# A different order where the experts begin, and no unread products ahead of the attention outputs' transposes

## The chip, the cores and the metric

The kernel runs on one Trainium2 chip, on all eight cores (two dies of four), as one program. Each core computes two of the 16 images and no data goes between cores. The metric is the device time in microseconds (us) of the slowest core, the median of the runs shown. PE is TensorE, DVE is VectorE, ACT is ScalarE, POOL is GpSimd and SP is the engine that issues the DMAs.

## What is computed

The reference is one forward pass over `x` of 16 x 128 x 32 x 32 (float32), each image being 1024 tokens of 128 channels:

```python
x = x + conv_attention(group_norm(x))           # linear attention, 8 heads of 32
t = tokens(x)
t = t + nsa_blocks(ln(t))                       # what most of the time goes to
t = t + moe(ln(t))                              # 8 experts, top 2, GELU
```

`nsa_blocks` has four attention layers, with a feed-forward part (256 wide, leaky ReLU) after the second and the fourth. Each attention layer adds `o @ Wo`, where `o` is the gated sum of three softmax attentions: over the means of blocks of four keys, over the token's own block and the best other block, and over a window of two tokens. In `moe` every token is routed by its logits, and `out = tokens + sum_e combine[:, e] * (gelu(tokens @ w1[e] + b1[e]) @ w2[e] + b2[e])`.

## The kernel before

After the convolutions (until about 110 us) the attention runs as a pipeline over 16 segments: four layers, two images, and two halves `g` of an image. A segment is 512 tokens, in four tiles of 128. A tile is two units of four heads, so there are 8 units to a segment (`PER`) and 128 in all (`UNITS`). Each engine walks the same loop `for s in range(UNITS + 1)` in an order that is written out by hand, and the engines meet through semaphores only. A unit of the second half (`g` = 1) works on two chunks of keys, one of the first half on one.

On PE, step s does the block scores, the transposes of the exponentials (`e_tok`), the products with the block values, the gather of the unit before through one-hot matrices (L1360, L1365) and the one-hot cumulation (L1423, L1424). Projections of coming segments and the tail of the segment before are placed in the steps by two tables. `TAIL` (L798) puts the tail of segment k into the steps 4 to 7 of segment k + 1: `ot`, the transposes of the attention outputs `o_tok`; `wo`, the product with Wo; and in layers with a feed-forward part `fht`, `ff1` twice and `ff2`. `ot` comes first of all in step 4. It waits for `o_ready`, the four sums of the segment that DVE makes in `add_terms` (L1838, its reduction is L1849). Ahead of that wait stands `keep_warm` (L1306): it issues `WARM[g]` products, 6 for the first half and 10 for the second, of 512 columns in bf16 into the bank that `ot` is to use. Nobody reads them, and the transposes write over them.

DVE's step s makes the one-hot candidates of unit s, the largest score of unit s + 1, then `add_terms`, own-block and window parts, and near its end the products of queries with gathered keys and their sums (L1794, L1800). POOL multiplies values with weights and sums (`weights`, `terms_of`), tile by tile, and makes the layer norms (`norm`, `ffn_norm`), all in one queue.

The experts begin inside the last steps. SP loads their weights (`mw1`, `mw2`, into the buffer of the own-block products) and then the two images' residual rows `x2`, which lie over the queries, the first image's when unit 119 is done with them, the second's at unit 127. DVE adds up the rows of group 0 (512 tokens) and takes their moments in `expert_rows(0)` (L1912), at the end of step 127; POOL makes the reciprocal roots in `row_norm(0)` (L1686), in its tile 62, between `weights` and `terms_of`; DVE normalises in `expert_norm(0)` (L1924), at the end of step 128. From there all engines follow one list, `FINISH` (L954), each doing its part of every entry: `channels` (transposes to channels), `logits`, `route`, `share`, `up` and `gelu`, `down`, `bias`, `add` (DVE adds an expert's output to x2), and `tail` n, the tail of segment 15 in six pieces (0 `ot`, 1 `wo`, 2 `fht`, 3 and 4 `ff1`, 5 `ff2`). Between `wo` and `fht` stands `norm_ffn` on POOL, and `leaky` on DVE stands between `ff1` and `ff2`.

Of the kernel before, what the change touches and what calls it, by code (L numbers as in the profile page):

```python
# [70 lines left out]
def build(nc, x, constants, tri, iota8, nsa_w, ffn_w, conv_wq, conv_wp, conv_wkv, conv_bn,  # L71
          moe_w1, moe_w2, moe_rw, moe_b1, moe_b2, x1_store, out):
    ctx = ExitStack()
    with ctx:
# [16 lines left out]
        identb = sb("identb", [P, P], BF16)  # L91
        maskb = sb("maskb", [P, HC * P], BF16)
# [167 lines left out]
        mw1 = own_flat[:, 0:EXPERTS * C].rearrange("p (e c) -> p e c", e=EXPERTS)  # L260
# [685 lines left out]
        def slots_of(seg):  # L946
# [6 lines left out]

        FINISH = [("channels", 0), ("up", 0, 0), ("up", 0, 1), ("logits", 0), ("gelu", 0, 0), ("gelu", 0, 1),  # L954
                  ("down", 0, 0), ("up", 0, 2), ("tail", 0), ("route", 0), ("tail", 1), ("share", 0), ("down", 0, 1), ("gelu", 0, 2),
                  ("norm_ffn",), ("bias", 0), ("up", 0, 3), ("tail", 2), ("add", 0, 0), ("tail", 3), ("tail", 4), ("gelu", 0, 3),
                  ("down", 0, 2), ("up", 0, 4), ("add", 0, 1), ("leaky",), ("down", 0, 3), ("up", 0, 5), ("gelu", 0, 4),
                  ("add", 0, 2), ("rows", 1), ("add", 0, 3), ("tail", 5), ("gelu", 0, 5), ("norm", 1), ("down", 0, 4), ("up", 0, 6),
                  ("down", 0, 5), ("up", 0, 7), ("add", 0, 4), ("channels", 1), ("gelu", 0, 6), ("logits", 1),
                  ("add", 0, 5), ("gelu", 0, 7), ("down", 0, 6), ("up", 1, 0), ("route", 1), ("gelu", 1, 0), ("down", 0, 7),  # L960
# [45 lines left out]
            eng.wait_ge(vdot_pool, units)  # L1006

        PARTS = 2
        WARM = (6, 10)

        WHOLE_UNITS = (2 * CH, CH)

# [16 lines left out]
        def layers():  # L1029
            with nc.Block() as block:  # L1030
                @block.sync
                def _(sp):

                    loads_and_spills(sp)

                    def next_weights(i):

                        filled(sp, ("wo", GROUPS * i + GROUPS - 1, 0))
                        sp.dma_start(w[:, i % 2], nsa_w[:, (i + 2) % LAYERS, :]).then_inc(w_loaded, 16)
                        sp.wait_ge(w_loaded, 16 * (i + 1))  # L1040

                    for k in range(SEGS):
                        g = k % G

                        evacuated(sp, max([("qk", k, R - 1), ("vg", k, R - 1)], key=X_USE.get))
                        sp.dma_start(kv_prev[1:P, g], kv[0:P - 1, g, R - 1]).then_inc(prev_in, 16)
                        if g:
                            sp.dma_start(kv_prev[0:1, g], kv[P - 1:P, g - 1, R - 1]).then_inc(prev_in, 16)
                        sp.wait_ge(prev_in, 16 * previous_loads(k + 1))
                        if k % GROUPS == 1 and 1 <= k // GROUPS < LAYERS - 1:  # L1050
                            next_weights(k // GROUPS - 1)

                    sp.wait_ge(own_ready, OWN_STEPS * SEGS)
                    sp.dma_start(mw1, moe_w1.rearrange("e d f -> d e f")).then_inc(experts_loaded, 16)
                    sp.dma_start(mw2, moe_w2.rearrange("e f d -> f e d")).then_inc(experts_loaded, 16)

                    sp.wait_ge(x1_spilled, 16 * IMAGES)
                    for b in range(IMAGES):
                        sp.wait_ge(kdot_ready, UNITS - PER * (IMAGES - 1 - b))
                        if b:  # L1060
                            sp.wait_ge(x1_back, 16 * b)
                        sp.dma_start(x2[:, T * b:T * (b + 1)], x1_store[b]).then_inc(x1_back, 16)
                    sp.wait_ge(experts_loaded, 32)
                    sp.wait_ge(x1_back, 16 * IMAGES)
                    for m in range(GROUPS):
                        b, g = divmod(m, G)
                        sp.wait_ge(outt_ready, m + 1)
                        sp.dma_start(out[b, :, g * BANK:(g + 1) * BANK], out_c[:, m * BANK:(m + 1) * BANK]).then_inc(out_stored, 16)
# [164 lines left out]
                def _(pe):  # L1233
# [7 lines left out]
                    def project(key):  # L1241
# [30 lines left out]
                        elif name == "vg":  # L1272

                            last = nc.tensor.matmul(bank[:, 0:HD + 3 * H], hT[:, tile_columns(R * g + n)], cur[:, WV:WV + HD + 3 * H],
                                                    start=True, stop=True)
                        elif name == "ot":
                            if n == 0:
                                keep_warm(bank, WARM[g])
                            pe.wait_ge(o_ready, R * (seg + 1))
                            for r in range(R):  # L1280
                                last = nc.tensor.transpose(bank[:, r * P:(r + 1) * P], o_tok[:, r, n * P:(n + 1) * P], ident)
                        elif name == "wo":
                            evacuated(pe, ("ot", seg, CH - 1))
                            for r in range(R):
                                for a in range(CH):
                                    last = nc.tensor.matmul(bank[:, r * C:(r + 1) * C], oT[:, a, r * P:(r + 1) * P],
                                                            cur[:, WO + a * C:WO + (a + 1) * C], start=(a == 0), stop=(a == CH - 1))
                        elif name == "ff1":
                            evacuated(pe, ("fht", seg, 0))
                            last = nc.tensor.matmul(bank, f_all[:, ffn_of(seg), F1 + n * P:F1 + (n + 1) * P], columns(fht_side(seg)),  # L1290
                                                    start=True, stop=True)
                        elif name == "ff2":

                            pe.wait_ge(leaky_ready, CH * (FFN_SEGS.index(seg) + 1))
                            for r in range(R):
                                for a in range(CH):
                                    last = nc.tensor.matmul(bank[:, r * C:(r + 1) * C], z_buf[:, a, r * P:(r + 1) * P],
                                                            f_all[:, ffn_of(seg), F2 + a * C:F2 + (a + 1) * C],
                                                            start=(a == 0), stop=(a == CH - 1))
                        last.then_inc(x_full, 1)  # L1300

                    def project_all(u, place):
                        for key in jobs_at(u, place):
                            project(key)

                    def keep_warm(bank, count):  # L1306

                        for n in range(count):
                            nc.tensor.matmul(bank, identb[:], maskb[:], start=True, stop=True)

                    def score_pair(u, pair):

# [191 lines left out]
                def _(pool):  # L1504
# [196 lines left out]
                    for tile in range(TILES):  # L1701
# [7 lines left out]
                            own_block_total(seg)  # L1709
                        gate(tile)  # L1710
                        weights(tile)
                        if tile == TILES - 2:
                            row_norm(0)
                        terms_of(tile)
                        if r == 1:
# [40 lines left out]
                def _(dve):  # L1756
# [221 lines left out]
                    for s in range(UNITS + 4):  # L1978
# [46 lines left out]
                        if s % CH == 0 and 2 <= s <= UNITS:  # L2025
                            tile = (s - 2) // CH
                            hide_first(tile)
                            selection_max(tile)
                        if s == UNITS - 1:
                            expert_rows(0)  # L2030
                        if s == UNITS:

                            evacuated(dve, ("e", UNITS - 2, G - 1))
                            expert_norm(0)
# [107 lines left out]
```

## Time and profile before

| | |
|---|---|
| median of 3 runs | 1142.87 us (1142.7 to 1147.39) |
| the profiled execution's own time | 1142.75 us |
| its span on core 7, the slowest | 1141.0 us |
| spans of cores 0 to 7 | 1135.3, 1133.5, 1139.0, 1136.8, 1135.9, 1136.4, 1136.0, 1141.0 us |
| mean granted TensorE clock | 0.970 to 0.980 |
| PE busy | 1056.0 us (93%) |
| DVE, ACT, POOL busy | 875.0, 757.1, 681.2 us (77%, 66%, 60%) |
| chain that ended last | PE 41%, DVE 29%, ACT 15%, POOL 8%, issue 7% |

Between the span and the profiled execution's own time lie 1.75 us. Cores 2 and 7 reach the first segment about 5 us later than the others, so they end last. The granted clock is 1.00 (2.4 GHz) or 0.50 (1.2 GHz); a window's mean between these is a mix. "Idle before" in square brackets tells how long an engine sat idle ahead of an instruction and which one released it. An instruction of PE on float32 shows as several matmuls, so "x8" transposes are four tiles.

### The profile page before, as it was taken

To read this page: it belongs to the slowest core of one execution; us is meant where nothing else is said; L and a number is where in the kernel's file an instruction comes from. 1 tells how busy PE (TensorE), PEld (TensorE's weight loads), DVE (VectorE), ACT (ScalarE), POOL (GpSimd) and SP (SyncE) were. 2 spreads that over 40 slices of the span, in tenths; PEclk is the share of its full clock that TensorE was granted. 3 is DMA by queue.
4 is the path that set the end of the run, shared out by engine and by line. 5 is a ranking of instruction groups with operands and counts; after the bars stand their busy time and mean duration, and the time that the engine had idled before them with its cause. 6 is when DMAs were issued, how large, how long until landed. Compare 5 with 4: busy or idle time off the path is not lost.

```text
span 1141.0 us, 22781 instructions; the slowest of 8 cores (1133.5 to 1141.0 us)
## 1 busy us (share of the span) xinstructions
PE 1056.0 (93%) x7524; PEld 732.4 (64%) x7524; DVE 875.0 (77%) x1801; ACT 757.1 (66%) x2365; POOL 681.2 (60%) x1072
## 2 busy tenths in 40 slices
PE   5988899999999999889998999999999998997898
PEld 2665566766776676666766676577657765665566
DVE  4353878788878887778687887797879786888686
ACT  2345687868686878577766787777777776772243
POOL 2112667586758684958586758684858576765210
PEclk9988999999999999999998999999999998997899
DMA  4000000000000000000000000000000000011000
GB/s 127 1 19 28 1 10 2 11 1 11 1 11 1 29 1 11 1 11 2 11 1 9 22 4 7 9 3 6 5 11 1 7 5 3 9 36 40 1 19 20
DMA packets 8034, 14.53 MB, mean 13 GB/s; under 512 B 1208, under 2 KB 3968, under 8 KB 7792
## 3 DMA queue, kind: packets, MB, share of 16 engines
q1 hardware_dynamic: 7920, 13.08, 3.6%
q8 instruction: 63, 1.03, 0.4%
q14 instruction: 51, 0.42, 0.1%
HBM read 6.80 MB, written 2.10 MB: 8 GB/s over the span
## 4 chain that ended last, share of the span: by engine, by line
PE 41%; DVE 29%; ACT 15%; POOL 8%; issue 7%; DMA 1%; SPq 0%; DVEq 0%; POOLq 0%; ACTq 0%
ACT e_tok L1136 7%; PE ps L1365 6%; DVE neg_max L1777 5%; PE ps L1326 4%; PE ps L1397 4%; DVE hot L1786 3%; DVE prod L1794 3%; DVE lg L1800 3%; PE ps L1490 2%; PE ps L1477 2%; POOL own_prod L1517 2%; ACT v_sel L1197 2%; DVE kv_part L1026 2%; DVE o_tok L1849 2%; PE ps L1412 2%
## 5 line engine op out<-in xcount | busy, mean ns | idle before, releaser
L1136 ACT ACTIVATE e_tok<-ps,neg_max 128x128 f32<-128x128 f32 (+1 forms) x384 | 156.6, 422 | 102.9 <-DVE neg_max L1777 102.8
L1365 PE MATMUL ps<-kv_part,hot 128*128 128x256 f32 x1152 | 188.4, 306 | 0.0
L1365 PEld LDWEIGHTS ps<-kv_part,hot 128*128 128x128 f32 x1152 | 155.2, 190 | 18.2 <-issue 10.4
L1326 PE MATMUL ps<-k_mean,big_a 32*128 32x256 f32 (+1 forms) x1024 | 153.8, 376 | 4.0 <-ACT e_tok L1136 3.4
L1794 DVE TENSOR_TENSOR prod<-ps,qs 128x512 f32<-128x512 f32 x128 | 87.7, 685 | 82.0 <-ACT v_sel L1197 81.4
L999 POOL TENSOR_TENSOR terms<-v_sel,pt 128x512 f32<-128x512 f32 x126 | 146.2, 1220 | 4.9
L1849 DVE TENSOR_REDUCE o_tok<-terms 128x256 f32<-128x1792 f32 (+1 forms) x64 | 141.3, 2208 | 0.4 <-POOL terms L1553 0.4
L1786 DVE TENSOR_SCALAR hot<-e_blk,e_top 128x512 bf16<-128x512 f32 x192 | 100.9, 534 | 37.3 <-ACT e_blk L1073 34.9
L1073 ACT ACTIVATE e_blk<-ps 128x512 f32<-128x512 f32 x192 | 116.3, 633 | 18.1 <-PE ps L1397 17.1
L1397 PE MATMUL ps<-const,e_tok 128*128 128x128 f32 x768 | 124.0, 284 | 2.1 <-ACT pv_t L1073 1.4
L1326 PEld LDWEIGHTS ps<-k_mean,big_a 32*128 32x128 f32 x1024 | 77.2, 184 | 53.3 <-issue 41.0
L1073 ACT ACTIVATE hot<-ps 128x512 fp32r<-128x512 f32 x192 | 111.1, 625 | 0.0
L1517 POOL TENSOR_TENSOR own_prod<-qs,kv 128x256 f32<-128x256 f32 (+1 forms) x64 | 105.8, 1663 | 5.8 <-ACT kv L1073 5.8
L1397 PEld LDWEIGHTS ps<-const,e_tok 128*128 128x128 f32 x768 | 84.1, 141 | 38.4 <-ACT hot L1073 10.9
L1360 PE MATMUL ps<-kv,hot 128*128 128x256 f32 x384 | 102.9, 391 | 0.0
L1197 ACT ACTIVATE v_sel<-ps 128x512 f32<-128x512 f32 x128 | 79.2, 619 | 21.4 <-PE ps L1365 13.1
L1777 DVE TENSOR_REDUCE neg_max<-ps 128x4 f32<-128x512 f32 (+1 forms) x96 | 90.9, 947 | 0.8 <-PE ps L1333 0.7
L1800 DVE TENSOR_REDUCE lg<-prod 128x16 f32<-128x512 f32 x128 | 87.8, 686 | 4.4
L1562 POOL TENSOR_TENSOR terms<-kv,pt 128x256 f32<-128x256 f32 (+1 forms) x64 | 89.4, 1398 | 0.1
L1625 POOL TENSOR_TENSOR sums<-sums,gates 128x24 f32<-128x24 f32 x64 | 15.1, 235 | 113.7 <-DVE sums L1826 112.7
L1136 ACT ACTIVATE e_tok<-ps,neg_last 128x256 f32<-128x256 f32 (+1 forms) x128 | 52.2, 421 | 41.6 <-DVE neg_last L1777 41.6
L1136 ACT ACTIVATION_READ_ACCUMULATOR e_tok<-ps,neg_max 128x1 f32 x384 | 79.0, 206 | 0.0
(241 smaller groups left out, 2314.1 us busy)
## 6 DMA issues: line engine op xcount, KB each, us to landing
kv_prev<-kv SPq DMA_DIRECT2D x16, 254.0 KB
w<-nsa_w SPq DMA_DIRECT2D x1, 1050.0 KB
w<-nsa_w SPq DMA_DIRECT2D x2, 525.0 KB, 3.6
kv<-x SPq DMA_DIRECT2D x2, 512.0 KB, 6.4
x_store<-v_sel SPq DMA_DIRECT2D x2, 512.0 KB, 2.6
own_prod<-moe_w SPq DMA_DIRECT2D x2, 512.0 KB, 4.7
qs<-x_store SPq DMA_DIRECT2D x2, 512.0 KB, 4.7
out<-kv SPq DMA_DIRECT2D x4, 256.0 KB, 2.0
```

Source lines behind the costliest of these rows:

```text
L999: return engine.tensor_tensor(terms[:, u // CH % 2, a * P:(a + 1) * P, 0:R].rearrange("p (h d) j -> p h j d", h=HC), v_sel[:, u % VSLOTS, ...
L1073: ins = nc.scalar.activation(dst, src, func, **kw)
L1136: nc.scalar.activation(e_tok[:, s % 2, h, 0:n], score(s, h), ACT.Exp, bias=max_of(s)[:, h:h + 1], accum_out=sums[:, t, 0, a * HC + h:a * H ...
L1326: last = nc.tensor.matmul(score(u, h), qT[rows, a, t * P:(t + 1) * P], k_mean[rows, seg // G % 2, a, 0:n], start=pair == 0, stop=False)
L1365: last = nc.tensor.matmul(dst, one, kv_part[:, c, part, a * HC + h, :], start=(c == 0 and part == 0), stop=(c == g and part == PARTS - 1))
L1397: last = nc.tensor.transpose(dst[:, h * P:(h + 1) * P], e_tok[:, s % 2, h, c * P:(c + 1) * P], ident)
L1517: nc.gpsimd.tensor_tensor(own_prod[:, slot:slot + n].rearrange("p j (h d) -> p j h d", h=H), q, keys, ALU.mult).then_inc(own_mul, 1)
L1777: nc.vector.tensor_reduce(max_of(u).rearrange("p (k b) -> p k b", k=PAIRS), scores(u), AX.X, ALU.max, negate=True).then_inc(negmax_ready, 1)
L1786: nc.vector.tensor_scalar(hot0[:, c, :], chunks(e_blk, u)[:, c, :], e_top[:, 0:1], None, ALU.is_ge).then_inc(hot0_ready, 1)
L1794: nc.vector.tensor_tensor(prod[:, u % 2], gathers[:, :, :, 0, :], q.unsqueeze(2).broadcast_to([P, HC, R, DH]), ALU.mult).then_inc(kdot_rea ...
L1800: nc.vector.tensor_reduce(lg[:, t, a * HC:(a + 1) * HC, R:2 * R], prod[:, u % 2], AX.X, ALU.add).then_inc(sel_ready, 1)
L1849: nc.vector.tensor_reduce(o_tok[:, r, :], terms[:, tile % 2, :, 0:terms_count(tile)], AX.X, ALU.add).then_inc(o_ready, 1)
```

## The change

It takes `keep_warm`, `WARM` and the call ahead of the wait for `o_ready` out. Where the experts begin it moves five things. SP issues the load of the first image's `x2` as soon as unit 119 is through, ahead of its wait for `own_ready` and the two weight loads, which keep their condition. `expert_rows(0)` goes on DVE from the end of step 127 to step 124. `row_norm(0)` goes on POOL from tile 62 to tile 61. `expert_norm(0)` stays where it was (its `if` is the same step written otherwise). In `FINISH`, the pieces 2, 3 and 4 of the last tail go behind the gelu of expert 3, the down product of expert 2, the up product of expert 4 and the adds of experts 0 and 1.

```diff
--- before.py
+++ after.py
@@ -953,8 +953,8 @@
 
         FINISH = [("channels", 0), ("up", 0, 0), ("up", 0, 1), ("logits", 0), ("gelu", 0, 0), ("gelu", 0, 1),
                   ("down", 0, 0), ("up", 0, 2), ("tail", 0), ("route", 0), ("tail", 1), ("share", 0), ("down", 0, 1), ("gelu", 0, 2),
-                  ("norm_ffn",), ("bias", 0), ("up", 0, 3), ("tail", 2), ("add", 0, 0), ("tail", 3), ("tail", 4), ("gelu", 0, 3),
-                  ("down", 0, 2), ("up", 0, 4), ("add", 0, 1), ("leaky",), ("down", 0, 3), ("up", 0, 5), ("gelu", 0, 4),
+                  ("norm_ffn",), ("bias", 0), ("up", 0, 3), ("add", 0, 0), ("gelu", 0, 3),
+                  ("down", 0, 2), ("up", 0, 4), ("add", 0, 1), ("tail", 2), ("tail", 3), ("tail", 4), ("leaky",), ("down", 0, 3), ("up", 0, 5), ("gelu", 0, 4),
                   ("add", 0, 2), ("rows", 1), ("add", 0, 3), ("tail", 5), ("gelu", 0, 5), ("norm", 1), ("down", 0, 4), ("up", 0, 6),
                   ("down", 0, 5), ("up", 0, 7), ("add", 0, 4), ("channels", 1), ("gelu", 0, 6), ("logits", 1),
                   ("add", 0, 5), ("gelu", 0, 7), ("down", 0, 6), ("up", 1, 0), ("route", 1), ("gelu", 1, 0), ("down", 0, 7),
@@ -1006,7 +1006,6 @@
             eng.wait_ge(vdot_pool, units)
 
         PARTS = 2
-        WARM = (6, 10)
 
         WHOLE_UNITS = (2 * CH, CH)
 
@@ -1050,16 +1049,16 @@
                         if k % GROUPS == 1 and 1 <= k // GROUPS < LAYERS - 1:
                             next_weights(k // GROUPS - 1)
 
-                    sp.wait_ge(own_ready, OWN_STEPS * SEGS)
-                    sp.dma_start(mw1, moe_w1.rearrange("e d f -> d e f")).then_inc(experts_loaded, 16)
-                    sp.dma_start(mw2, moe_w2.rearrange("e f d -> f e d")).then_inc(experts_loaded, 16)
-
                     sp.wait_ge(x1_spilled, 16 * IMAGES)
                     for b in range(IMAGES):
                         sp.wait_ge(kdot_ready, UNITS - PER * (IMAGES - 1 - b))
                         if b:
                             sp.wait_ge(x1_back, 16 * b)
                         sp.dma_start(x2[:, T * b:T * (b + 1)], x1_store[b]).then_inc(x1_back, 16)
+                        if b == 0:
+                            sp.wait_ge(own_ready, OWN_STEPS * SEGS)
+                            sp.dma_start(mw1, moe_w1.rearrange("e d f -> d e f")).then_inc(experts_loaded, 16)
+                            sp.dma_start(mw2, moe_w2.rearrange("e f d -> f e d")).then_inc(experts_loaded, 16)
                     sp.wait_ge(experts_loaded, 32)
                     sp.wait_ge(x1_back, 16 * IMAGES)
                     for m in range(GROUPS):
@@ -1274,8 +1273,6 @@
                             last = nc.tensor.matmul(bank[:, 0:HD + 3 * H], hT[:, tile_columns(R * g + n)], cur[:, WV:WV + HD + 3 * H],
                                                     start=True, stop=True)
                         elif name == "ot":
-                            if n == 0:
-                                keep_warm(bank, WARM[g])
                             pe.wait_ge(o_ready, R * (seg + 1))
                             for r in range(R):
                                 last = nc.tensor.transpose(bank[:, r * P:(r + 1) * P], o_tok[:, r, n * P:(n + 1) * P], ident)
@@ -1302,11 +1299,6 @@
                     def project_all(u, place):
                         for key in jobs_at(u, place):
                             project(key)
-
-                    def keep_warm(bank, count):
-
-                        for n in range(count):
-                            nc.tensor.matmul(bank, identb[:], maskb[:], start=True, stop=True)
 
                     def score_pair(u, pair):
 
@@ -1709,7 +1701,7 @@
                             own_block_total(seg)
                         gate(tile)
                         weights(tile)
-                        if tile == TILES - 2:
+                        if tile == TILES - 3:
                             row_norm(0)
                         terms_of(tile)
                         if r == 1:
@@ -2026,9 +2018,9 @@
                             tile = (s - 2) // CH
                             hide_first(tile)
                             selection_max(tile)
+                        if s == UNITS - 4:
+                            expert_rows(0)
                         if s == UNITS - 1:
-                            expert_rows(0)
-                        if s == UNITS:
 
                             evacuated(dve, ("e", UNITS - 2, G - 1))
                             expert_norm(0)
```

## Rows read from the trace of the kernel before

**Rows 1.** The page: granted clock, in 40 slices of the span, tenths of full speed.
```profile
PEclk9988999999999999999998999999999998997899
```

**Rows 2.** Timeline (start, us, engine, line, operation): a long wait, 230 to 240.
```profile
232.50 2.32 PE L1309 MATMUL ps<-maskb,identb 128*128 128x512 bf16 x10
...
232.65 2.54 DVE L1849 TENSOR_REDUCE o_tok<-terms 128x256 f32<-128x2304 f32 x1
...
235.24 1.09 PE L1281 MATMUL ps<-const,o_tok 128*128 128x128 f32 x8 [0.43 <-DVE o_tok L1849]
```

**Rows 3.** Timeline of the same columns: a short wait, 176 to 180.
```profile
176.38 2.54 DVE L1849 TENSOR_REDUCE o_tok<-terms 128x256 f32<-128x2304 f32 x1
...
177.63 1.46 PE L1309 MATMUL ps<-maskb,identb 128*128 128x512 bf16 x6
...
178.97 1.09 PE L1281 MATMUL ps<-const,o_tok 128*128 128x128 f32 x8
```

**Rows 4.** Core 7, PE before its clock fell, and windows of that stretch.
```profile
476.99 0.41 PE L1388 MATMUL ps<-const,pv_t 128*128 128x128 f32 x2 [1.16 <-ACT pv_t L1073]
...
479.70:483.10 3.40, 3.09 (x19) 2.41 (x20) 0.91 (x2) 0.78 (x1) 3.32 (x3) 0.50 0.00 0
483.10:486.70 3.60, 1.78 (x12) 1.37 (x11) 2.85 (x8) 1.71 (x10) 3.02 (x8) 1.00 0.01 2
```

**Rows 5.** Windows (length; busy PE, PEld, DVE, ACT, POOL; clock; DMA): core 3, low.
```profile
362.90:369.70 6.80, 6.80 (x30) 4.18 (x29) 4.94 (x7) 4.39 (x18) 1.57 (x6) 0.50 0.03 6
```

**Rows 6.** Timeline of PE: first output transposes of segments 3 and 4, cores 3 and 7.
```profile
341.55 1.09 PE L1281 MATMUL ps<-const,o_tok 128*128 128x128 f32 x8 [0.43 <-DVE o_tok L1849]
...
398.98 1.09 PE L1281 MATMUL ps<-const,o_tok 128*128 128x128 f32 x8
...
347.10 1.09 PE L1281 MATMUL ps<-const,o_tok 128*128 128x128 f32 x8 [0.43 <-DVE o_tok L1849]
...
402.68 1.09 PE L1281 MATMUL ps<-const,o_tok 128*128 128x128 f32 x8
```

**Rows 7.** Windows of core 7: behind a long wait, later, and behind a short one.
```profile
235.24:249.00 13.76, 13.76 (x104) 10.01 (x105) 12.00 (x27) 9.65 (x32) 12.44 (x17) 1.00 0.01 1
249.00:256.10 7.10, 5.33 (x43) 3.72 (x42) 5.89 (x14) 4.17 (x17) 4.35 (x9) 1.00 0.00 0
179.00:218.00 39.00, 38.95 (x320) 28.86 (x319) 28.95 (x54) 30.42 (x99) 22.78 (x35) 1.00 0.02 6
```

**Rows 8.** Timeline where the experts begin: DVE, POOL and PE, 1018 to 1041.
```profile
1018.83 0.30 DVE L1836 RECIPROCAL inverse<-sums 128x24 f32<-128x24 f32 x1 [2.71 <-POOL sums L1625]
...
1030.27 0.24 POOL L1625 TENSOR_TENSOR sums<-sums,gates 128x24 f32<-128x24 f32 x1 [4.49 <-DVE sums L1826]
...
1034.85 2.11 POOL L999 TENSOR_TENSOR terms<-v_sel,pt 128x512 f32<-128x512 f32 x2
...
1036.41 2.88 DVE L1929 TENSOR_SCALAR e_tok<-qs,mv,rstd 128x128 f32<-128x128 f32 x4
...
1039.35 1.11 PE L1439 MATMUL ps<-const,e_tok 128*128 128x128 f32 x4 [5.19 <-DVE e_tok L1929]
...
1040.06 2.29 DVE L1849 TENSOR_REDUCE o_tok<-terms 128x256 f32<-128x2048 f32 x1
```

**Rows 9.** Windows of core 7 at the end: before the last transposes, and later.
```profile
1036.00:1049.70 13.70, 9.57 (x26) 6.13 (x27) 10.86 (x13) 3.51 (x5) 9.80 (x16) 0.50 0.12 38
1063.30:1070.20 6.90, 5.94 (x14) 3.56 (x14) 1.82 (x4) 2.73 (x4) 0.58 (x1) 0.51 0.00 0
```

**Rows 10.** Chain that ended last, in order of time (start, us, what), 1045 to 1070.
```profile
1049.99 2.16 PE ps L1309 x10
...
1053.85 2.04 PE ps L1286 x16
...
1059.40 3.14 POOL hn L1533 x4
...
1064.27 3.75 PE ps L1290 x4
```

## What the change does to the time, predicted before it was run

> **What bounds the kernel now.** I read the cores' spans first, then the page's busy shares and chain, then single stretches. PE is busy 93% of the span and holds 41% of the chain, DVE holds 29%: neither bounds alone. In segments whose units work on two chunks (`g` = 1) PE runs without a gap, 38.95 of 39.00 us behind a short wait [rows 7]. Behind a long wait it is busy for 13.76 us on end, and then leaves 1.77 of 7.10 us open, so that DVE and the gather set the pace there [rows 7]. The page's clock line is mostly 9 and 8 [rows 1]. At the end the chain goes through one engine at a time, with PE idle for 5.19 us ahead of `channels` 0 [rows 8].
>
> **Removed: the products.** There are eight sites of 6 (short waits, behind a first half) and eight of 10 (long waits, behind a second half). First what they cost as work. At the short site they start at 177.63 and the fourth sum ends at 176.38 + 2.54 = 178.92; the transposes start at 178.97, 0.05 us later [rows 3]. At the long site the sum ends at 235.19 and the transposes start at 235.24 [rows 2]. All 15 sites inside the loop look like this, so there the products end with or before the wait and removing them gives nothing back. What they leave is idle PE: 1.34 us at a short site (177.63 to 178.97) and 2.74 us at a long one (232.50 to 235.24).
>
> What idle time does to the clock is the step on which the sum rests. Core 7 fell to 0.50 at 479.70 after an idle of 1.16 us and small matmuls, and came back at 483.10; from there it was busy for 1.78 of 3.60 us and did not fall [rows 4]. Half a stretch of idle can thus be borne, and a short gap among little work can bring a fall. An idle of 2.74 us right before transposes is the longest that the loop would have. I take it that each of the seven long sites in the loop makes the clock fall, and one of the eight short ones, since 1.34 us lies between nothing and the tolerated 1.82.
>
> The Trainium skill speaks against the change here: "TensorE: Matmul & The Clock Gate", Part 1, says that the throttled clock is the default and that activity releases it. By that rule an engine that stops filling its waits returns to 1.2 GHz by itself. The two windows agree in one case and not in the other [rows 4].
>
> A fall's price: core 3 was at half clock from 362.90 to 369.70, PE busy all 6.80 us [rows 5]. Its first output transposes of two segments lie 398.98 - 341.55 = 57.43 us apart, core 7's, which had no fall between, 402.68 - 347.10 = 55.58 [rows 6]. So 1.85 us. Nothing would be the price where the engines behind PE are late anyway; 3.4 us, half of 6.80, where PE is the bound all through. I take 1.85 behind long waits (the row is of such a segment, and PE has slack later in it), 1.6 as the low bound (3.4 less the 1.77 us that PE leaves open in [rows 7]), and 2.5 behind a short wait, nearer to 3.4, because PE has no slack there. Loop: 7 x 1.85 + 1 x 2.5 = **+15.45 us**.
>
> At the last site the fourth sum ends at 1040.06 + 2.29 = 1042.35 [rows 8], seven us before the products run, and the chain itself goes through them for 2.16 us [rows 10]. There removing them gains 2.16, unless the clock, low until 1049.70 [rows 9], stays low through the transposes and `wo` (about 0.45 + 2.04 us of the chain that would double), which makes it +0.3. I take **-1.6 us**.
>
> **Moved: the experts' beginning.** `row_norm(0)` stands on POOL ahead of the last tile's but one `terms_of`, so it can delay that tile's term sums. In tile 61 it is followed by an idle of POOL of 4.49 us [rows 8], so its price there is hidden; this cover is only gone if `expert_rows(0)` is late. That step goes to DVE's step 124, ahead of which DVE waits 2.71 us for POOL's gate sums at 1018.83 [rows 8]: it takes about 2 us, and what it delays is taken from that wait or from the next. Should neither cover hold, the last segment begins 2 us later. Its x2 rows have to be there by then: SP issues them about 38 us earlier than now, as unit 119 ends then, and nothing stands before them in SP's queue but the second spill. The weights' loads are then behind the x2 load instead of ahead of it; they wait for the same `own_ready` as now, and are first used behind the idle of 5.19 us. What the move gains: `terms_of` begins at 1034.85 [rows 8], later by up to 2.05 us than POOL was done with its weights, and the sums of tile 62 with it. The normalisation on DVE, 2.88 us for four tiles [rows 8], stays where it was and waits for the last gathered values more than for POOL. Between 0 and -2.05; I take **-1.05 us**.
>
> **Moved: three pieces of the last tail.** PE waits for `fht`'s rows (POOL makes them from 1059.40 for 3.14 us) and then does `fht` and both `ff1` [rows 10]. Now `down` 2 and `up` 4, about 3.5 us of PE work that today comes at 1068, can be done while POOL makes the rows. The second thing is the clock: `ff1` ran for 3.75 us at 0.51 [rows 9, 10], since PE was idle before; with work in that gap it can be full, 1.9 us less. Against it, `leaky` and `ff2` come behind more entries. From 0 (`fht` is late behind `up` 4 by as much as the gap gave) to -4.6 (1.9 and some 2.7 us of matmuls off the path); I take **-2.3 us**, a little over the clock's part alone.
>
> **The sum** is made against the profiled execution's own time, 1142.75 us, which is the median of the runs (1142.87) to 0.1 us; span and time differ by 1.75, unchanged. 1142.75 + 15.45 - 1.6 - 1.05 - 2.3 = 1153.25, say **1153 us**.
>
> **The rivals.**
> A, the clock stays up: the waits are borne as the half-idle window was [rows 4]. For it: even the longest, 2.74 us, is little against the 57 us of a segment. Against it: a fall after 1.16 us [rows 4]. The loop's term is then 0: 1142.75 - 4.95 = 1137.8 us. It decides the sign once fewer than three of the falls come, since 3 x 1.85 = 5.55 is what the end gives.
> B, the short waits fall too: 1.34 us is longer than the 1.16 ahead of the known fall [rows 3, 4]. Against it: the work around a short wait is dense, as the 39 us behind it show [rows 7], while that fall lay between small matmuls. Each costs 2.5: 1142.75 + 12.95 + 8 x 2.5 - 4.95 = 1170.75 us. This is the slow end; it decides once half of the eight fall.
> C, the falls come but are hidden: DVE's chain after a long wait leaves PE 1.77 of 7.10 us open [rows 7], and each costs some 0.5 us: 1142.75 + 3.5 - 4.95 = 1141.3 us. Against it: the 1.85 measured between two cores [rows 6].
> D, the products are part of what holds the clock down where it is low today: without them three stretches in the loop come up too, 3 x 1.85 less than A, 1132.3 us.
>
> The Trainium skill has a rule that would make D's sign ("TensorE: Matmul & The Clock Gate", Part 1): a peak-current limiter takes the whole die to 13/16 of the clock once three of its cores run dense matmuls, and less work would then lift it. The windows read 1.00 with all eight cores at work [rows 7], so the trace disagrees and D's chance is small.
>
> **How the numbers follow.** The forecast (falls at the long sites, few at the short ones) has a chance of 0.64, A 0.14, B 0.12, C 0.08, D 0.02. The forecast's own bounds: 7 x 1.6 with the best end, 2.16 + 2.05 + 4.6 gained, gives 1142.75 + 11.2 - 8.8 = 1145.1; 7 x 3.4 with no gain at the end gives 1142.75 + 23.8 + 0.3 = 1166.9. C and B are taken in, A and D stay outside, so 1140 to 1171 holds the time 8 times in 10. A measurement of this kernel tells 0.5% from no change, which is 1137.2 to 1148.6. Faster gets half of A and D, 0.08; same the other half, C, and the part of the forecast in which falls cost 1.6 and the end gains nearly all, 0.08 + 0.08 + 0.05 = 0.21; slower 0.71.
>
> **What would show it.** In the changed profile: PE idle ahead of the first output transposes of 1.3 and 2.7 us; the clock 0.50 for some 7 us behind each long wait; the distance between the first transposes of consecutive segments longer by about 1.85 us where a fall lies between; behind short waits 1.00 and an unchanged distance. At the end, the transposes right behind `up` 2, POOL's `terms_of` of tile 62 some 1 to 2 us sooner after the weights, and `ff1` at a full clock, with `down` 2 in the gap before it. It is wrong if the clock falls at no long wait, at most of the short ones, or if segments with a fall are no longer than before.

## The result, and the profile after

The changed kernel takes 1161.48 us, the median of six runs, against 1145.93 us for six runs of the kernel before. The ratio is 1.0147 (95% interval 1.0123 to 1.0171): slower, as forecast, but by 15.6 us between these medians, where the forecast of 1153 us is only 7.1 away. One of the changed kernel's six runs, with 1210.4 us, had one die at a lower mean clock than the other, and the ratio leaves it out. The difference comes out of two larger terms of opposite sign.

The change was also described wrongly above in one point: the diff does move `expert_norm(0)`, from the end of step 128 to the end of step 127. The line `if s == UNITS - 1:` that stays in the diff belongs to `expert_rows(0)` before and to `expert_norm(0)` after.

The page of the changed kernel (of core 0, its slowest; the page of before is of core 7), where the PE clock answers to [rows 1]:

```profile
span 1160.2 us, 22540 instructions; the slowest of 8 cores (1150.9 to 1160.2 us)
PE 1048.0 (90%) x7396; PEld 735.8 (63%) x7396; DVE 879.5 (76%) x1801; ACT 758.5 (65%) x2365; POOL 683.3 (59%) x1072
PEclk9988899989998999899988999999899998999899
PE 46%; DVE 30%; ACT 12%; issue 6%; POOL 5%; DMA 1%; SPq 0%; DVEq 0%; ACTq 0%; POOLq 0%
```

PE has 128 instructions less, is busy for 8 us less, and holds 46% of the chain instead of 41%. The other engines' busy time is the same to 5 us. The clock line has more eights. In what follows, a fall is a stretch at half clock (0.50) that the kernel before doesn't have. Core 0 falls behind all seven long waits of the loop; six of them show as eights, and the one behind segment 9, 6.8 us from 721.4, doesn't show at this resolution.

The long wait behind segment 1 in the timeline of core 7 (here L1278 are the transposes, L1283 is `wo`, L1841 the sum), to be read against [rows 2]:

```profile
226.29 0.38 PE L1416 MATMUL ps<-hot,trib 128*128 128x512 bf16 x1 [0.42 <-DVE hot L1778]
226.66 2.53 DVE L1841 TENSOR_REDUCE o_tok<-terms 128x256 f32<-128x2304 f32 x1
229.34 1.94 PE L1278 MATMUL ps<-const,o_tok 128*128 128x128 f32 x8 [2.67 <-DVE o_tok L1841]
235.26 3.78 PE L1283 MATMUL ps<-w,hn 128*128 128x128 f32 x16
```

The idle time is the 2.7 us that the product group filled. Behind it the same eight transposes take 1.94 us instead of 1.09, and `wo` 3.78. The windows of core 7 over the same stretch (start:end, length, busy PE, PEld, DVE, ACT, POOL, clock, DMA share, GB/s):

```profile
229.10:239.30 10.20, 9.96 (x50) 8.00 (x51) 5.96 (x11) 4.32 (x15) 9.20 (x13) 0.50 0.01 2
239.30:250.00 10.70, 10.64 (x79) 7.14 (x78) 9.84 (x21) 6.79 (x20) 4.32 (x5) 1.00 0.00 0
```

Half clock for 10.2 us, from the wait on, with PE busy in nearly all of it. [Rows 5], from which the price was taken, show 6.8 us that began 20 us behind a wait.

A short wait on the same core, to be read against [rows 3]:

```profile
171.44 0.38 PE L1416 MATMUL ps<-hot,trib 128*128 128x512 bf16 x1
...
173.09 1.07 PE L1278 MATMUL ps<-const,o_tok 128*128 128x128 f32 x8 [1.28 <-DVE o_tok L1841]
```

It idles 1.28 us, and the transposes keep their duration.

The distances between the first transposes of consecutive segments, taken from the PE timelines of core 7 (us; the seven odd rows of the loop contain a long wait's aftermath):

| from segment | before | changed | difference |
|---|---|---|---|
| 0 (short) | 56.27 | 56.25 | 0.0 |
| 1 (long) | 55.62 | 60.06 | +4.4 |
| 3 (long) | 55.58 | 59.96 | +4.4 |
| 5 (long) | 63.65 | 67.84 | +4.2 |
| 7 (long) | 63.65 | 69.51 | +5.9 |
| 9 (long) | 55.58 | 58.51 | +2.9 |
| 11 (long) | 55.56 | 59.69 | +4.1 |
| 13 (long) | 64.43 | 64.00 | -0.4 |
| 14 (short) | 53.46 | 50.67 | -2.8 |
| 15, to the end | 89.00 | 87.24 | -1.8 |

The six short waits that are not listed differ by less than 0.1 us. The seven long rows sum up to 25.5 us (six falls, and 0.4 us less behind segment 13, where it stayed up behind the wait), the end gives 4.6 back, and the net of 20.9 is what core 7's spans show once their starts are taken off (its first transposes come at 173.1 instead of 179.0: 1156.0 - 1141.0 + 5.9 = 20.9). Over the eight cores, 48 of the 56 long waits of the loop are followed by a segment that is longer by 1.6 us or more, and none of the 64 short ones by more than 0.5. In 45 of the 48 the clock goes to 0.50 within 2 us of the transposes' start; on cores 1 and 6 behind segment 5 it does so 22 us later, for 10.2 us, and on core 2 behind segment 13 it does so for 3.4 us only, also 22 us later. The time of the slowest core rose by less than 20.9 us, since the slowest core of before was one that started 5 us late, and the slowest after is one that started early with all seven falls.

### The profile page after: what moved, and what is told of

It reads as the page before. It is cut to its first block, busy times and chain, and to the rows that moved or that the text cites. A ratio compares the mean times of both kernels' runs of the same rounds, so it can differ in the third digit from the quotient of the medians.

```text
span 1160.2 us, 22540 instructions; the slowest of 8 cores (1150.9 to 1160.2 us)
## 1 busy us (share of the span) xinstructions
PE 1048.0 (90%) x7396; PEld 735.8 (63%) x7396; DVE 879.5 (76%) x1801; ACT 758.5 (65%) x2365; POOL 683.3 (59%) x1072
## 4 chain that ended last, share of the span: by engine, by line
PE 46%; DVE 30%; ACT 12%; issue 6%; POOL 5%; DMA 1%; SPq 0%; DVEq 0%; ACTq 0%; POOLq 0%
PE ps L1357 6%; PE ps L1318 5%; ACT e_tok L1135 5%; DVE neg_max L1769 5%; DVE o_tok L1841 5%; PE ps L1389 5%; PE ps L1283 4%; DVE hot L1778 3%; DVE prod L1786 3%; DVE lg L1792 3%; PE ps L1404 2%; ACT v_sel L1196 2%; PE ps L1278 2%; PE ps L1482 2%; PE ps L1325 2%
## 5 line engine op out<-in xcount | busy, mean ns | idle before, releaser
L1135 ACT ACTIVATE e_tok<-ps,neg_max 128x128 f32<-128x128 f32 (+1 forms) x384 | 156.6, 422 | 101.7 <-DVE neg_max L1769 101.5
L1318 PE MATMUL ps<-k_mean,big_a 32*128 32x256 f32 (+1 forms) x1024 | 158.5, 387 | 4.0 <-ACT e_tok L1135 3.4
L999 POOL TENSOR_TENSOR terms<-v_sel,pt 128x512 f32<-128x512 f32 x126 | 150.3, 1253 | 4.8
L1841 DVE TENSOR_REDUCE o_tok<-terms 128x256 f32<-128x1792 f32 (+1 forms) x64 | 141.3, 2207 | 1.1 <-POOL terms L1545 1.1
L1778 DVE TENSOR_SCALAR hot<-e_blk,e_top 128x512 bf16<-128x512 f32 x192 | 103.9, 550 | 47.4 <-ACT e_blk L1072 44.7
L1389 PE MATMUL ps<-const,e_tok 128*128 128x128 f32 x768 | 127.2, 290 | 0.8 <-ACT hot L1072 0.3
L1318 PEld LDWEIGHTS ps<-k_mean,big_a 32*128 32x128 f32 x1024 | 80.2, 191 | 56.0 <-issue 42.2
L1554 POOL TENSOR_TENSOR terms<-kv,pt 128x256 f32<-128x256 f32 (+1 forms) x64 | 93.0, 1453 | 0.1
L1579 POOL TENSOR_TENSOR ls<-lg,smax 128x64 f32<-128x64 f32 x64 | 23.1, 361 | 99.3 <-DVE smax L1814 83.9
L1416 PE MATMUL ps<-hot,trib 128*128 128x512 bf16 x192 | 73.6, 383 | 7.9 <-DVE hot L1778 7.7
```

The source lines that it names most:

```text
L999: return engine.tensor_tensor(terms[:, u // CH % 2, a * P:(a + 1) * P, 0:R].rearrange("p (h d) j -> p h j d", h=HC), v_sel[:, u % VSLOTS, ...
L1135: nc.scalar.activation(e_tok[:, s % 2, h, 0:n], score(s, h), ACT.Exp, bias=max_of(s)[:, h:h + 1], accum_out=sums[:, t, 0, a * HC + h:a * H ...
L1318: last = nc.tensor.matmul(score(u, h), qT[rows, a, t * P:(t + 1) * P], k_mean[rows, seg // G % 2, a, 0:n], start=pair == 0, stop=False)
L1389: last = nc.tensor.transpose(dst[:, h * P:(h + 1) * P], e_tok[:, s % 2, h, c * P:(c + 1) * P], ident)
L1778: nc.vector.tensor_scalar(hot0[:, c, :], chunks(e_blk, u)[:, c, :], e_top[:, 0:1], None, ALU.is_ge).then_inc(hot0_ready, 1)
L1841: nc.vector.tensor_reduce(o_tok[:, r, :], terms[:, tile % 2, :, 0:terms_count(tile)], AX.X, ALU.add).then_inc(o_ready, 1)
```

## The experiments

Each kernel was timed against the kernel before on the same chip, but not all on one chip; the median of before was 1142.9 to 1145.9 us, so kernels are compared by their ratios and by the distances on single cores. "Distance" is that of the table, "the end" its last row.

**1. The products alone out.** From the kernel before, `WARM`, its call and `keep_warm` are taken out and nothing is moved:

```diff
-        WARM = (6, 10)
...
-                            if n == 0:
-                                keep_warm(bank, WARM[g])
...
-                    def keep_warm(bank, count):
...
```

> The kernel before with the unread products alone taken out, nothing moved. Theory 1 (each long wait brings a fall of about 10 us at half clock that costs some 4.3 us; the moves at the experts' beginning save about 4.6): 1142.9 + 24 - 1 = 1162 to 1168 us, slower than the changed kernel by 3 to 5 us. Theory 2 (the moves themselves cost, and the products' absence costs only my predicted 1.85 a fall): 1150 to 1156 us, faster than the changed kernel.

Measured: 1176.08 us, ratio 1.0251 (1.0218 to 1.0284), against 1.0147 with the moves. Theory 2 is out: the moves don't cost, they save. The time is 8 us over the upper end of theory 1, and the profile says where. The windows of cores 4 and 6 near the end of the same execution:

```profile
1110.00:1155.00 45.00, 45.00 (x232) 33.65 (x231) 31.70 (x141) 16.32 (x24) 4.55 (x6) 0.81 0.03 12
...
1110.00:1155.00 45.00, 44.15 (x266) 32.34 (x265) 35.97 (x157) 19.38 (x28) 4.54 (x6) 1.00 0.05 18
```

Cores 4 and 5 stand at 0.81 of the clock for the last 65 us and need 101.5 and 101.2 us from the last transposes to the end, where core 6 needs 90.1. The other six cores' spans are 1157.2 to 1167.7 us. With the 1.8 us between span and time, the slowest of them would give 1169.5, 1.5 us above theory 1's range. So the ratio of 1.0251 is not the price of the missing products alone.

**2. The moves alone.** The changed kernel with the products back:

```diff
+        WARM = (6, 10)
...
                         elif name == "ot":
+                            if n == 0:
+                                keep_warm(bank, WARM[g])
                             pe.wait_ge(o_ready, R * (seg + 1))
...
+                    def keep_warm(bank, count):
...
```

> The changed kernel with the products back, so only the moves at the experts' beginning. Theory 1: no fall at the long waits, 0.4% faster than before, about 1138 us. Theory 2: 1145 us or more, since the moves cost.

Measured: 1136.02 us, ratio 0.9914 (0.9883 to 0.9944). The products are worth 1.0147 / 0.9914, some 2.3% of the time or 25 us, and the moves save nearly 10. On every core the last distance is 50.6 to 50.7 us and the end 84.7 (on one 87.5), that is 7.1 us less than before; the rest of the gain is in the slowest core of the runs of before. In two of these twelve that core had a lower mean clock than most others (0.959 and 0.963), so it may carry further stretches of low clock there; no trace shows it.

**3 and 4. The long waits' products alone, and the short waits' alone.** `WARM = (0, 10)` and `WARM = (6, 0)`.

> The changed kernel with 10 products back ahead of the long waits and none ahead of the short ones. Theory 1: the short waits' 1.34 us of idle brings no fall, so the same as with all products, about 1138 us. Rival: the short waits' idle adds up with other idle to falls when the long waits' are gone; then 1143 us or more.

Measured: 1138.76 us, ratio 0.9932 (0.9909 to 0.9955), within the interval of the second kernel.

> The changed kernel with 6 products back ahead of the short waits and none ahead of the long ones. Theory 1: the same falls as in the changed kernel, behind the long waits, so its time to 1 us (about 1160). Rival: part of the loss lies at the short waits; then 1155 us or less.

Measured: 1162.84 us, ratio 1.0138 (1.0105 to 1.0171), the changed kernel's. So the six products ahead of each short wait do nothing that can be measured, and all of the loss is at the long waits. That settles rival B: no trace of the kernels without these six shows a fall behind a short wait.

**5 and 10. Fewer products at the long waits.** `WARM = (6, 5)`, and then `WARM = (6, 2)`.

> As the second kernel (moves in, 6 products ahead of the short waits), with 5 instead of 10 ahead of the long ones, so that PE idles about 1.6 us there instead of 2.7. Theory 1a (an idle of that length is borne, as the short waits' 1.3 us is in the kernel with the long products alone): no fall behind the long waits and 1136 us. Theory 1b (any gap well over the short waits' 1.3 us brings the fall): falls at most long sites and 1150 to 1160 us. In between: some sites and some cores fall, 1140 to 1150.

> As the kernel with five products ahead of the long waits (1136.4 us, hardly a fall), with two, so that PE idles about 2.3 us there. If the loss grows with the idle time: falls at part of the long sites and 1140 to 1155 us. If 2.3 us is still borne: 1136. If it is like 2.7: 1160.

Five products: 1136.41 us, ratio 0.995 (0.992 to 0.998). Two products: 1161.27 us, ratio 1.0165 (1.0143 to 1.0187). The timelines of the first long wait with five (core 7), and of the one behind segment 3 with two (core 0):

```profile
231.61 1.24 PE L1309 MATMUL ps<-maskb,identb 128*128 128x512 bf16 x5
231.76 2.54 DVE L1849 TENSOR_REDUCE o_tok<-terms 128x256 f32<-128x2304 f32 x1
...
234.36 1.09 PE L1281 MATMUL ps<-const,o_tok 128*128 128x128 f32 x8 [1.51 <-DVE o_tok L1849]
```

```profile
337.87 0.59 PE L1309 MATMUL ps<-maskb,identb 128*128 128x512 bf16 x2
338.02 2.54 DVE L1849 TENSOR_REDUCE o_tok<-terms 128x256 f32<-128x2304 f32 x1
...
340.61 1.97 PE L1281 MATMUL ps<-const,o_tok 128*128 128x128 f32 x8 [2.15 <-DVE o_tok L1849]
```

With 1.51 us idle no transposes of the loop slow down, and two of the eight cores fell once (58.57 us from segment 9, where 55.6 is usual). With 2.15 us idle the transposes take 1.97 us at this wait on all eight cores; behind segment 1 two of the eight fell, though their idle time is the same (2.16 us). In that execution cores 4 and 5 again stood at 0.81 for 65 us and set the time; the other six spans are 1143.1 to 1150.3 us, so the falls alone cost less than with no products. In two of the other three runs two neighbouring cores had spans over 1161 us, at a lower mean clock (0.953) than the rest, so the ratio of 1.0165 is not the price of the falls alone. Five products are as good as ten on every distance in the loop but those two. What was measured is this ladder: behind the long waits, a fall at 2 of 56 places with 1.51 us idle, at 34 with 2.15, at 45 with 2.67; behind the short ones, at none of 64 with 1.28.

**6. The last site.** `if n == 0 and seg < SEGS - 1:` ahead of the call.

> Moves in, all products in except those ahead of the last segment's transposes. Theory 1 (the same mechanism at the end: low clock through the transposes and Wo, as in the changed kernel, whose stretch from those transposes to the end is 87.2 us against 84.7 with products): 84.7 becomes 87.2, about 1138.5 us. My prediction's step (removing them gains 1.6 there): 1134.5.

Measured: 1138.33 us, ratio 0.9963 (0.9939 to 0.9987), and the end is 87.0 to 87.2 us on seven cores (88.6 on one) instead of 84.7. The timeline of core 6 there:

```profile
1048.61 1.50 PE L1281 MATMUL ps<-const,o_tok 128*128 128x128 f32 x8 [2.86 <-DVE o_tok L1849]
...
1050.88 3.76 PE L1286 MATMUL ps<-w,hn 128*128 128x128 f32 x16 [0.78 <-ACT hn L1073]
```

Removing these ten costs 2.3 us on a core; my step had a gain of 1.6.

**7, 8 and 12. The moves one by one.** The seventh kernel is the one before with the list of the end changed alone:

```diff
-                  ... ("up", 0, 3), ("tail", 2), ("add", 0, 0), ("tail", 3), ("tail", 4), ("gelu", 0, 3),
-                  ("down", 0, 2), ("up", 0, 4), ("add", 0, 1), ("leaky",), ...
+                  ... ("up", 0, 3), ("add", 0, 0), ("gelu", 0, 3),
+                  ("down", 0, 2), ("up", 0, 4), ("add", 0, 1), ("tail", 2), ("tail", 3), ("tail", 4), ("leaky",), ...
```

> The kernel before with nothing changed but the three pieces of the last tail moved in the list of the end. If the order's gain is what I measure in the kernel with all moves, the stretch from the last segment's transposes to the end goes from 89.0 to about 84.7 us, and the time is some 4 us below before, 1138 to 1142. Rival: that gain needs the rows to be ready earlier; then 88 us and 1144.

Measured: 1138.89 us, ratio 0.9954 (0.9938 to 0.9969). The end is 84.8 to 85.0 us on six cores (85.9 on two) instead of 89.0, with the last distance as before. The timeline of core 0, in the place of [rows 10]:

```profile
1059.98 3.14 POOL L1533 TENSOR_SCALAR hn<-xa,mv,rstd 128x128 f32<-128x128 f32 x4
...
1063.26 0.63 PE L1252 MATMUL ps<-const,hn 128*128 128x128 f32 x4 [0.30 <-POOL hn L1533]
...
1064.85 1.95 PE L1290 MATMUL ps<-hT,f_all 128*128 128x512 f32 x4 [0.96 <-ACT hT L1073]
```

PE idles 0.30 us ahead of `fht`, where it had idled 3.34, and `ff1` takes 1.95 us instead of 3.75. The full clock in `ff1` accounts for 1.8 of the 4.1 us. The other 2.3 fit the 3.0 us by which the idle time shrank; they were not measured by themselves.

The eighth kernel has the other moves alone (x2's load, rows, roots, normalisation).

> The kernel before with the other moves alone: rows, their norm and the load of x2 earlier, the list of the end untouched. If these give the part ahead of the last transposes: the distance between the last two segments' first transposes goes from 53.5 to 50.7 us, the end stays at about 89, and the time is some 3 us below before, 1140 to 1143. Rival: the earlier load or DVE's step 124 disturbs the loop, and the distance of the segment before grows from 64 us.

Measured: 1141.21 us, ratio 0.9965 (0.9943 to 0.9988); the last distance is 50.6 to 50.7 us, the distance before it stays at 64.4 on most cores, and the end is 88.7 to 88.8 on seven (91.3 on one). All three are as expected. The timeline of core 2, whose first transposes come 0.6 us before those of core 7 in [rows 8]:

```profile
1031.35 1.05 DVE L1929 TENSOR_SCALAR e_tok<-qs,mv,rstd 128x128 f32<-128x128 f32 x4
...
1032.37 2.59 POOL L999 TENSOR_TENSOR terms<-v_sel,pt 128x512 f32<-128x512 f32 x2
...
1036.99 2.29 DVE L1849 TENSOR_REDUCE o_tok<-terms 128x256 f32<-128x2048 f32 x1 [0.68 <-POOL terms L1553]
```

The third sum starts at 1036.99 instead of 1040.06, which is 2.5 us sooner once these 0.6 are taken off. Two things stand earlier: POOL's products (1032.37 against 1034.85), since the roots no longer stand ahead of them, and the normalisation, which no longer stands right ahead of the sum in DVE's queue. The normalisation is also shorter there, 1.05 us instead of 2.88. In [rows 8] it ran beside POOL's products, here ahead of them; that this makes the difference was not tested. The twelfth kernel parts them:

```diff
-                        if s == UNITS - 1:
+                        if s == UNITS:
                             evacuated(dve, ("e", UNITS - 2, G - 1))
                             expert_norm(0)
```

> As the kernel with all moves and all products, with the experts' normalisation on DVE put back from the end of step 127 to the end of step 128, where it stood before; rows, moments, reciprocal roots and x2's load stay early. If the normalisation's place gives the 2.8 us by which the last transposes came sooner (it stood in DVE's queue ahead of the third term sum): the distance between the last two segments' transposes goes back from 50.7 to 53 or more. If POOL's roots out of the way of the products give it: it stays at 51.3 or less.

Measured: 1137.34 us, ratio 0.9955 (0.994 to 0.9969), last distance 51.8 to 52.0 us. It lies between the two expectations: the normalisation's step is worth 1.1 us and the rest of the row moves 1.7. (The end is 84.7 us on four cores and 85.8 to 86.4 on the four others, with 3.4 us more at half clock there, so a late normalisation may cost more than the distance shows.) The two groups of moves about add up: 2.8 and 4.1 on a core, 7.1 with both.

**9. One long wait without products,** that of segment 3: `if n == 0 and seg != 3:`.

> Moves in, all products in except the ten ahead of one long wait, that of segment 3. If each fall has its own price: all eight cores stand at half clock for 10.2 us from that wait on, the distance from segment 3's transposes to segment 4's goes from 55.6 to 59.9 us, every other distance stays, and the time is 1136 + 4.3 = 1140.3 us. Rival (falls cost only where others went before, by their sum): 1136 to 1138.

Measured: 1145.44 us, ratio 1.0025 (0.9995 to 1.0056). The distance grew on every core: 59.8 to 60.0 us on six cores, which were at half clock for 10.2 us, and 58.4 on the two that were so for 6.8. That is 4.3 and 2.8 us for one fall, so each has its own price and the rival is out. But the time rose from the second kernel's by 9 us (the ratio from 0.9914 to 1.0025), not by 4.3. The windows of core 0 and then of core 1, at a place 390 us later, in the same execution:

```profile
735.30:742.10 6.80, 6.80 (x30) 4.26 (x28) 4.81 (x7) 4.49 (x19) 1.45 (x5) 0.50 0.02 5
```

```profile
735.30:742.10 6.80, 6.20 (x45) 4.20 (x47) 5.21 (x10) 5.79 (x22) 1.38 (x4) 1.00 0.06 18
```

Core 0, the slowest, has two more falls (66.81 us instead of 63.65 from segment 7, 57.46 instead of 55.58 from segment 9), 5 us together, and core 1 neither. From segment 9 one core in eight falls in the kernel with the long products alone too, and one in that of the seventh experiment; here five of the eight do. That a delay of 4 us shifts the other segments into such falls fits, but it was not tested by itself.

**11. Products that outlast the wait.** `WARM = (6, 16)`.

> As the kernel with ten products, with sixteen ahead of the long waits: they take 16 x 0.215 = 3.4 us against a wait that ends 2.74 us after their start, so each outlasts the wait by 0.7 us. If PE is the bound behind the wait: 7 x 0.7 = 5 us more, 1141. If PE's slack later in the segment takes it up: 1136.

Measured: 1145.76 us, ratio 1.0025 (1.0003 to 1.0047). The timeline of core 0 at the first long wait:

```profile
225.87 3.62 PE L1309 MATMUL ps<-maskb,identb 128*128 128x512 bf16 x16
226.03 2.54 DVE L1849 TENSOR_REDUCE o_tok<-terms 128x256 f32<-128x2304 f32 x1
...
229.32 1.04 PE L1281 MATMUL ps<-const,o_tok 128*128 128x128 f32 x8
```

The transposes start 0.7 us late. The segment before is longer by that (56.94 us) and the one behind by 0.2 shorter (55.4), so an overrun costs 0.5 us, in seven places 3.5. The rest of the loss of nearly 10 us is again in falls elsewhere. Five cores have 67.3 us from segment 7 and 57.3 from segment 9. The two slowest, cores 2 and 6, have 67.3 from segment 5 where the five have 62.9, and 88.7 to the end instead of 84.6. Neither sum that I wrote down has this.

No kernel had a lower ratio than the second, the moves with the products kept: 0.9914 of before and 0.977 of the changed kernel. Its interval overlaps with those of most kernels that keep products at the long waits.

## Why the prediction was right and wrong

**Right: products cost nothing in the loop, and the long waits fall without them.** On core 7 the distances at the short waits stayed to 0.1 us, and the transposes came as late as before, held by the sum. The low clock behind the long waits was the step on which the sum rested, and it was there in 45 of 56 places, where I had assumed all. Rival A (no fall) is out by the windows, rival C (falls hidden at 0.5 us each) by the distances. The Trainium skill ("TensorE: Matmul & The Clock Gate", Part 1) says that the low clock is the default and activity releases it. The trace agrees in these 45 places, with 0.50 behind 2.67 us of idle time, and not in the other 11, which idle as long.

**Wrong in size: a fall's price, 1.85 us.** This is the step that failed. It measured 4.3 us (five of core 7's six falls cost 4.1 to 5.9, one 2.9; and 4.3 in the ninth experiment). The row that I priced it by was of a stretch of 6.8 us in another part of the segment. In four of core 7's six the clock is low when the transposes start, for 10.2 us in all, so that `ot` and `wo` run at half clock, which is 0.85 + 1.74 us of it (1.94 against 1.09, and 3.78 against the 2.04 of [rows 10]), and so does the work behind them. The other two, behind segments 7 and 9, begin 0.5 and 1.1 us after the transposes' start and last 6.8; the one behind segment 7 costs 5.9 because the clock falls again 24 us on, for 10.2 us. The ninth experiment has both lengths behind one wait, 2.8 us for 6.8 and 4.3 for 10.2. So about 1 us of the error is the place and 1.5 the length. My upper bound of 3.4 was too low as well, because it bounded the price by half of the 6.8 us that one row showed. The loop's term was 15.45 us and is 25.5 on core 7.

**Wrong: one short wait falls (+2.5).** None did, nor did the kernel without the short products lose anything. The number came from the 1.16 us idle of [rows 4]; that row shows that idle time alone doesn't decide, and I used it as if it did.

**Wrong: the last site gains 1.6.** I took the sum at 1040.06 [rows 8] for the fourth of the segment. It is the third; a line of the timeline of before shows the fourth:

```profile
1049.22 2.55 DVE L1849 TENSOR_REDUCE o_tok<-terms 128x256 f32<-128x2304 f32 x1 [0.41 <-POOL terms L1553]
```

It ends at 1051.77 and the transposes started at 1051.98. The chain of waits named the products, since they ended last by 0.2 us, not because they cost their 2.16. So at most these 0.2 us were to be gained, and the low clock costs 2.3 us there: the step missed by 3.9. The size of the reduction's input would have told the tiles apart, 2304 elements for a fourth tile as in [rows 2] and 2048 for this one.

**Wrong in size: the rows, -1.05.** They gave 2.8, beyond my bound of 2.05. Experiments 8 and 12 split it: 1.7 for POOL's roots and the rows out of the way, which is in the bound, and 1.1 for the place of the normalisation, of which I had written that it stays where it was. That was a misreading of the diff, and the 2.88 us of DVE in [rows 8] stood ahead of the third sum without a price in my working. What I called hidden (DVE's step 124, POOL's tile 61, the load) was hidden: the distance before stayed.

**Wrong in size: the tail, -2.3.** The mechanism was right in both halves (the idle time ahead of `fht` went from 3.34 to 0.30 us, `ff1` came up to full clock), and the gain is 4.1, near the best bound of 4.6. I had taken little over the clock's half.

Together: the loop 10 us too low, the last site 3.9 too low, the two moves 3.6 too little gain. The time of 1161 us lies in the range, and below the forecast's own upper bound of 1166.9, but by luck: a fall cost more than the 3.4 us of that bound, and the moves, which it took as worth nothing, gave 7.1 us back.

Rival D had a chance of 0.02, on the ground that the windows read 1.00. In its sign it did not occur. But a clock of 0.81 did, in two of the kernels tried: the windows of the first experiment show it on two cores.

## What to carry to other kernels

Price a low clock by the work that stands in it: an engine's wait is filled for what comes right behind the wait, and a stretch that fell elsewhere is no measure of it. Fill the waits whose idle time brings a fall, and not beyond their end: here five products at the long waits did what ten did, the six at the short ones did nothing, and with sixteen the time was nearly 10 us longer, 3.5 of it in the overruns themselves. And when the chain names an instruction ahead of a wait, look up when the awaited result was ready before counting that instruction as a gain; a wait's last partner is found by the shape of its input, not by being near in time.

## What the runs showed of the hardware

**A third level of the clock.** In the traces of two kernels (the first experiment's, and the one with two products) cores 4 and 5, and only they, stood at 0.81 for about 65 us near the end, while the other six read 1.00 in the windows above. The profile records 0.81 as one level over these 65 us; it is not a mix of 1.00 and 0.50. The Trainium skill ("TensorE: Matmul & The Clock Gate", Part 1) has a peak-current limiter that takes a whole die to 13/16, which is 0.8125, once three of its cores run dense matmuls. The level agrees. That it takes a whole die does not in these traces, since cores 6 and 7 read 1.00 at the same time. But in one execution of the second kernel (1242.78 us, of which there is no trace) all four cores of the other die had a mean clock of 0.825 to 0.828, against 0.978 to 0.981 on this one, so a level near it is seen on a whole die too. On the two cores it cost 11 us each. What brings it was not found. The first experiment's kernel had spans of 1172 us or more in four of its five runs, each time on one or two pairs of neighbouring cores, and not always the same pair.

**The same wait, the same idle, and another outcome.** Behind segment 1 of the changed kernel core 7 fell and core 3 did not. Its transposes:

```profile
234.54 1.06 PE L1278 MATMUL ps<-const,o_tok 128*128 128x128 f32 x8 [2.67 <-DVE o_tok L1841]
```

They sat idle for the same 2.67 us and took 1.06. Four of the eight cores fell there, and all eight two segments later. The length of the wait doesn't decide it alone; when the wait comes has a part. The three kernels without products at the long waits (the changed one, the first and the fourth experiment's) have 9 cores that reach the first segment some 5 us later than the others, and none of these fell behind segment 1, where 14 of the other 15 did. What the chip goes by stays open. A kernel's loss by such waits is thus a count of falls that differs between cores, and in the changed kernel's trace the slowest core has seven where the mean is 5.6.
